# A gated cross-attention and feed-forward block: three pieces of work put elsewhere in the order of ScalarE and VectorE

### What is the reference?

```python
def reference(x, ctx_512, g_xattn, g_ffn, Wq, w_kc_q, w_kc_kv, W_qr, W_kr, Wo, wq_gate, s_gate, ...):
    # x (4, 512, 512), context (4, 64, 128); H = 16 heads, K = 128, D_CQ = 384, R = 64, HID = 1408
    x = x + tanh(g_xattn[0]) * xattn(layernorm(x), ctx_512, ...)
    x = x + tanh(g_ffn[0]) * ffn(layernorm(x), ...)
    return x

def xattn(hidden_q, kv_c, Wq, w_kc_q, w_kc_kv, W_qr, W_kr, Wo):
    q_hk = (hidden_q @ Wq.T).reshape(b, s, H, K)
    q_big = einsum('bshk,hkq->bshq', q_hk, w_kc_q)
    kv_rope = kv_c * cos[None] + rotate_half(kv_c) * sin[None]
    q_r = einsum('bshq,hqr->bhsr', q_big, W_qr)
    k_r = einsum('bld,hdr->bhlr', kv_rope, W_kr)
    attn = softmax(einsum('bhsr,bhlr->bhsl', q_r, k_r), axis=-1)
    ctx_c = einsum('bhsl,bld->bhsd', attn, kv_rope)
    ctx_lat = einsum('bhsd,hkd->bshk', ctx_c, w_kc_kv)
    return ctx_lat.reshape(b, s, H * K) @ Wo.T

def ffn(x, wq_gate, s_gate, wq_up, s_up, wq_down, s_down):
    # qlinear: W = (wq - 128.0) * scale[:, None]; x @ W.T
    return qlinear(silu(qlinear(x, wq_gate, s_gate)) * qlinear(x, wq_up, s_up), wq_down, s_down)
```

### What does the change do?

Four things are done.

- ScalarE copies the pair products `t2` (parts 2 and 3) before the first square of Wq; the second, third and fourth square now come behind `v` 9, 11 and 12 (before: two squares ahead of the copies, the others behind `v` 9 and 11).
- The transposed rows of the fourth tile (n = 3) get a place of their own in `work`, as the third tile's had. Their DMA waits for the last `v` and no more for the scores of the tile two before it. As that place is also half of the odd tiles' transposed probabilities, the probabilities of the second tile now wait for the scores of the fourth.
- ScalarE makes the fourth tile's rows between the two halves of the first tile's exponential, and not behind them.
- On VectorE the thirteenth tile's residual (`residual(NT - 4)`) comes ahead of the last tile's feed-forward sums, and the weight flag behind them.

```diff
@@ buffers
-        third_xt = work[:, 5120:5632].bitcast(FP16).rearrange("p (s c t) -> p s c t", s=2, c=DCH)
+        first_homes = {n: work[:, 5120 + (n - 2) * 512:5632 + (n - 2) * 512].bitcast(FP16)
+                       .rearrange("p (s c t) -> p s c t", s=2, c=DCH) for n in (2, 3)}
@@ transpose_rows (SP)
                 sp.wait_ge(x_lo_ready, n + 1)
-                if n == 2:
+                if n in first_homes:
                     sp.wait_ge(v_filled, 2 * PAIRS)
                 elif n >= 2:
                     sp.wait_ge(scores_ready, n - 1)
-                dst = third_xt if n == 2 else xt[:, m]
+                dst = first_homes.get(n, xt[:, m])
@@ transpose_probabilities (SP)
                 if t == 1:
-                    sp.wait_ge(scores_ready, 3)
+                    sp.wait_ge(scores_ready, 4)
@@ ScalarE, folding
             act.wait_ge(v_scales_ready, 2)
-            squares_of(wq, wq_loaded, WQ_PARTS, 0)
-            squares_of(wq, wq_loaded, WQ_PARTS, 1)
             copy_t2(2)
             copy_t2(3)
+            squares_of(wq, wq_loaded, WQ_PARTS, 0)
             for v in range(PAIRS, 2 * PAIRS):
                 first_part_of_v(v)
-                if v in (PAIRS + 1, PAIRS + 3):
-                    squares_of(wq, wq_loaded, WQ_PARTS, 2 + (v - PAIRS - 1) // 2)
+                if v in (PAIRS + 1, PAIRS + 3, PAIRS + 4):
+                    squares_of(wq, wq_loaded, WQ_PARTS, (PAIRS + 1, PAIRS + 3, PAIRS + 4).index(v) + 1)
@@ ScalarE, exponentials(0)
                     for n, shifted, ready in ((0, half_shifted_ready, half_exp_ready),
                                               (1, shifted_ready, exp_ready)):
+                        if n == 1:
+                            rows(LAG, LAG, LAG % 2)
                         act.wait_ge(shifted, 1)
@@ ScalarE, loop over tiles
-                if i + LAG < NT:
+                if 1 <= i < NT - LAG:
                     later_rows(i + LAG)
@@ VectorE, loop over tiles
                 if i == NT - 1:
-                    weight_flag()
+                    residual(NT - 4)
                 if i >= NT - TPB:
                     sums_of_duo_rows(i - (NT - TPB))
-
-            residual(NT - 4)
+            weight_flag()
             residual(NT - 3)
@@ scores_of (PE)
-                x_t = third_xt if isinstance(i, int) and i == 2 else xt[:, m]
+                x_t = first_homes.get(i, xt[:, m]) if isinstance(i, int) else xt[:, m]
```

### Where does the old version spend its time?

The page is one execution under the profiler, slowest core; times in us unless marked ns, Lnnn a source line. Parts: engine busy times, 40 slices in busy tenths (PEclk is TensorE's granted clock), DMA queues, the critical chain, the costliest instruction groups (busy, mean ns, idle before and its releaser), DMA issues.

```text
span 466.4 us, 6497 instructions
## 1 busy us (share of the span) xinstructions
PE 457.9 (98%) x2218; PEld 224.5 (48%) x2218; DVE 333.2 (71%) x511; ACT 262.7 (56%) x350; POOL 254.0 (54%) x277
## 2 busy tenths in 40 slices
PE   8999999999999999999999999999999999999997
PEld 5734488544444444444444444444444444444444
DVE  1678898774898877879888777776553777776233
ACT  2687968525446535477572666767750666674000
POOL 0000004278766478779985689976641688876000
PEclk9999999999999999999999999999999999999999
DMA  7996033484569767667775000000795000000111
GB/s 267 422 369 259 0 93 112 137 248 91 112 166 196 158 165 159 137 172 157 137 143 84 1 0 2 1 1 1 162 185 142 9 0 1 1 1 1 67 46 67
DMA packets 88336, 52.17 MB, mean 112 GB/s; under 512 B 80112, under 2 KB 80624, under 8 KB 86768
## 3 DMA queue, kind: packets, MB, share of 16 engines
q1 hardware_dynamic: 88016, 51.61, 42.5%
q10 hardware_dynamic: 288, 0.16, 0.1%
HBM read 28.16 MB, written 4.19 MB: 69 GB/s over the span
## 4 chain that ended last, share of the span: by engine, by line
PE 90%; ACT 3%; DMA 2%; DVE 2%; issue 1%; SPq 1%; ACTq 0%; DVEq 0%
PE psum L1708 29%; PE psum L1737 16%; PE psum L1688 16%; PE psum L1658 15%; PE psum L1617 6%; PE psum L1567 3%; ACT g_region L885 2%; PE psum L1531 2%; DMA work<-x_parts 1%; PE psum L1543 1%; PE psum L1650 1%; PE psum L1518 1%; ACT v_region L907 1%; DMA v_region<-x_rows 1%; PE psum L1524 1%
## 5 line engine op out<-in xcount | busy, mean ns | idle before, releaser
L1708 PE MATMUL psum<-v_region,g_region 128*128 128x512 f16 x544 | 123.3, 379 | 0.9 <-issue 0.9
L1688 PE MATMUL psum<-v_region,work 128*128 (+1 forms) x384 | 85.3, 379 | 0.8 <-DVE x_res L1330 0.8
L1708 PEld LDWEIGHTS psum<-v_region,g_region 128*128 128x128 f16 x544 | 53.1, 98 | 65.3 <-issue 1.3
L1658 PE MATMUL psum<-g_region,work 128*128 (+1 forms) x360 | 80.0, 379 | 0.9 <-DMA work<-x_parts 0.9
L1688 PEld LDWEIGHTS psum<-v_region,work 128*128 128x128 f16 x384 | 37.5, 98 | 45.8 <-issue 1.0
L1737 PE MATMUL psum<-g_region,v_region 128*128 128x512 f16 (+1 forms) x246 | 56.2, 360 | 0.0
L1658 PEld LDWEIGHTS psum<-g_region,work 128*128 128x128 f16 x360 | 35.1, 98 | 43.8 <-DMA work<-x_parts 1.4
L727 POOL TENSOR_TENSOR spare<-work,spare 128x1024 f16<-128x1024 f32 x16 | 34.1, 2131 | 15.1 <-ACT spare L966 15.0
L1486 DVE TENSOR_TENSOR psum<-psum,down_row 128x512 f32<-128x512 f32 x15 | 10.5, 700 | 41.2 <-PE psum L1737 41.2
L856 POOL TENSOR_TENSOR work<-work 128x512 f32<-128x512 f32 x22 | 28.0, 1275 | 16.2 <-ACT work L1071 16.2
L1737 PEld LDWEIGHTS psum<-g_region,v_region 128*128 128x128 f16 x246 | 24.1, 98 | 24.5
(11 more groups left out here) (164 smaller groups left out, 767.9 us busy)
## 6 DMA issues: line engine op xcount, KB each, us to landing
work<-in_wffn SPq DMA_DIRECT2D x15, 512.0 KB, 4.5
v_region<-in_wo SPq DMA_DIRECT2D x4, 1024.0 KB, 16.3
x_res<-in_wq SPq DMA_DIRECT2D x4, 1024.0 KB, 14.9
out<-spare SPq DMA_DIRECT2D x15, 256.0 KB, 2.0
g_region<-in_wkcq SPq DMA_DIRECT2D x4, 768.0 KB, 16.2
x_res<-in_x SPq DMA_DIRECT2D x3, 1024.0 KB, 5.0
g_region<-in_wqr SPq DMA_DIRECT2D x4, 384.0 KB, 14.9
g_region<-in_wkckv SPq DMA_DIRECT2D x1, 1024.0 KB, 6.8
```

Source lines behind the costliest of these rows:

```text
L1658: last = nc.tensor.matmul(scores_ps(k)[:, n * 512:(n + 1) * 512], x_t[:, sx, c, :], g_at(sy, c, b, n), start=c == 0 and sx + sy == 0, stop ...
L1688: last = nc.tensor.matmul(out_ps(k), pt[:, m, sx, q, :], v_at(q, sy, b), start=q == 0 and sx + sy == 0, stop=q == PAIRS - 1 and sx == 1)
L1708: last = nc.tensor.matmul(ps, blocks(w, c), operand(o, sx, c), start=begin and c == 0 and (sx, w) == terms[0], stop=end and c == 1 and (sx ...
```

### How fast was the old version?

| | before |
|---|---|
| median of 3 runs | 468.57 us (468.05 to 468.98) |
| the profiled execution's own time | 468.17 us |
| its span in the profile | 466.4 us |
| PE busy | 457.9 us (98%), 2218 matmuls |
| DVE busy | 333.2 us (71%) |
| ACT busy | 262.7 us (56%) |
| POOL busy | 254.0 us (54%) |
| granted clock, mean | 1.0 |

### Did it help?

Change in run time: +0.87%.

The changed kernel takes 472.25 us (median of 6 runs, 471.86 to 473.99) where the kernel before takes 468.57 us: the ratio is 1.0087, with a 95% interval of 1.0069 to 1.0105. It is slower by some 3.7 us, and lies outside the range that was given.

The account below looks back on a forecast made before the run. TensorE, busy for 98% of the span, was taken to bound the kernel, so only its few waits counted. The terms -0.3 - 0.9 + 1.7 = +0.5 us gave 469.1 us, range 467.9 to 470.3 us.

Parts of the forecast that it names:

- the copies: First stage, ScalarE's pair-product copies ahead of the squares: VectorE's low part starts at 55.14 us, not 55.50; 0.3 us won.
- the fourth tile: Transpose of the fourth tile's rows: it can start about 3 us sooner, so TensorE's whole 0.9 us wait goes.
- the late flag: End of attention: flag at 243.07 us, fifteenth tile's attention at 243.8, not 242.22; 1.6 us lost, +1.7 in the sum.
- reading the flag into a register: TensorE, ahead of transposing the last probabilities: reading the flag costs perhaps 0.2 us more.
- strongest way to a slower time: Late copies delay the feed-forward's first operands, or over 2 us idle costs TensorE clock: 470.5 us; slower by over 0.2%: 0.34.
- The residual ahead: VectorE, end of attention: the 0.82 us wait ahead of the fifteenth tile's attention goes, already taken off the 1.6 us lost.

### Why was the prediction wrong?

**The main cause.** The changed kernel is 3.7 us slower (472.25 us against 468.57 us, ratio 1.0087) because VectorE's weight flag now comes last in its work at the end of the attention, while TensorE still waits for that flag ahead of the last tile's transposes. TensorE stands idle for 4.0 us there, and its next twelve matmuls then run at half the clock. With the old order of VectorE alone put back the kernel took 468.67 us, the time of before. With the new order kept, and TensorE's wait moved behind the fifteenth tile's attention, it took 467.70 us. So VectorE's new order does no harm by itself: the loss comes from the place where TensorE waits for the flag.

**Where the forecast missed.** It was +0.5 us, made up of -0.3 us for the copies, -0.9 us for the fourth tile and +1.7 us for the late flag. The two profiled executions are 4.1 us apart: -0.14 us up to the first scores, +0.66 us from there to the thirteenth tile's attention, and +3.60 us from there to the feed-forward. So two steps failed: in these traces the late flag costs 1.9 us more than forecast, and the stretch with the fourth tile 1.6 us more.

**That the late flag would hold up TensorE** was forecast and came true. The order of pieces on VectorE was added up rightly: I had the flag at 243.07 us and it came at 243.64 us, in a trace in which VectorE was 0.57 us behind the other at that point.

**The size of it is the first step that failed.** The prediction put the cost of this part at 1.7 us: TensorE's transpose right after the flag, the attention behind it 1.6 us late, and perhaps 0.2 us more for reading the flag into a register, of which the sum took half. No row stood behind those 0.2 us. From the start of the thirteenth tile's attention to the feed-forward the traces show 3.6 us more, 24.04 us before and 27.64 us after. It is made up of three terms:

- The fifteenth tile's attention begins 14.96 us after that start, and not 12.22: +2.74 us against the 1.6 us forecast. Between the writing of the flag (243.64 us) and the first matmul (245.04 us) lie 1.40 us, in which TensorE's program only reads the flag into a register; the trace has 0.85 us for the load itself and 0.17 and 0.03 us for two register instructions behind it. The trace of the kernel before had such a read too: flag written at 239.78 us, load 0.48 us, transpose at 240.79 us, 1.01 us after the flag. There it ran under the matmuls of the attention, which ended at 240.52 us, so TensorE stood idle for only 0.27 us, and I took the read for nearly nothing. Once the flag came last, no matmul was left to cover it. Why the load itself takes 0.85 us here and 0.48 us there stays open.
- The twelve matmuls take 4.44 us and not 2.75: +1.69 us. After the idle 4.0 us the granted clock is 0.50, 1.2 GHz, until about 249 us. The prediction had this only as its strongest way to a slower time. It was no side case, for the idle stretch followed from its own sum. With 15 matmuls that nothing uses put into the wait, the twelve took 2.75 us and the kernel 470.51 us (ratio 1.0041 in place of 1.0087, some 2 us); in the traces that stretch went from 27.64 to 26.43 us, so 1.2 us of the 3.6 us is the clock's. By the Trainium skill, "TensorE: Matmul & The Clock Gate", Part 1, TensorE's default state is the throttled one and activity releases it; this trace agrees, with 1.00 before the wait, 0.50 after it and 1.00 again by 250 us.
- Ahead of the feed-forward the kernel before stood for 0.85 us, the changed one for 0.02 us: -0.83 us. The profile names no releaser for that wait, and the forecast did not touch it. In the kernel with the 15 matmuls it was 0.47 us, which is why the trace gives back 1.2 us there and not 1.7 us. What it waits for stays open.

**The fourth tile was forecast to win 0.9 us; it won nothing.** This is the second step that failed. It assumed that a transpose issued 3 us sooner also lands sooner. It was issued 3.06 us sooner, right behind 2 MB of x and 1 MB of weights, took 9.67 us in place of 5.93 us, and landed 0.68 us later. TensorE's wait grew from 0.87 to 1.69 us, and in the four traces of other kernels with the same issue order it is 1.3 to 1.9 us. With the transpose put ahead of those loads (and VectorE's old order) the wait was gone, and the kernel took 468.04 us against 468.67 us with the loads ahead. These 0.6 us are not clear of the scatter of the runs (ratios 0.9981 to 1.0000 and 0.9987 to 1.0013). More was not won because the next transpose, of the first tile's probabilities, then took 8.52 us behind the same loads and made TensorE wait 1.0 us. The DMA engines were equally full at that time before and after the change, so an earlier issue behind the same loads brought nothing: a DMA share of 0.99 and 414 GB/s from 92 to 96 us before, 1.00 and 407 GB/s after (the last two columns of the windows, before first).

```profile
92.00:96.00 4.00, 4.00 (x20) 1.82 (x19) 3.52 (x12) 0.64 (x2) 3.16 (x3) 1.00 0.99 414
```

```profile
92.00:96.00 4.00, 4.00 (x20) 1.84 (x19) 3.52 (x12) 1.06 (x1) 2.83 (x3) 1.00 1.00 407
```

In "DMA: Bandwidth & Descriptors", section "Issuing engines are not separate DMA queues", the Trainium skill says that DMAs started by ScalarE, SyncE or GpSimd all run on the same 16 DMA engines and interleave there; the trace agrees in so far as loads and transposes, all issued by SyncE here, held each other up.

That it landed even later than before is not settled: the first tile's probabilities, whose transpose is now issued at 96.92 us, 2.4 us sooner than before, are then in flight beside it, but no run took them away.

**The copies ahead of the squares were forecast to win 0.3 us.** The first scores begin at 83.50 us in place of 83.64, 0.14 us sooner. It is no proof: in the profiled executions of the experiments, whose program is the same up to there, that moment lies between 82.64 and 84.08 us. In the stage itself the 0.6 us wait for ScalarE's copy went, and TensorE's two waits for `v`'s low parts, 0.34 and 0.54 us, came to nearly the sum of the two waits of before (0.60 and 0.34 us). ScalarE had the same work up to that point and only the order was new, as the prediction said, but VectorE's low part, forecast to start at 55.14 us in place of 55.50, started at 55.36 us, also 0.14 us sooner and not 0.36. With VectorE's old order put back, these parts and the fourth tile together left the time at a ratio of 1.000 (0.9987 to 1.0013).

**The residual ahead** was taken to save the wait of 0.8 us, and this came true: that wait is in no trace with the new order. With TensorE's wait for the flag moved out of the way the kernel took 467.70 us, and 468.67 us with VectorE's old order, 1 us apart. It is also faster than the kernel before (ratio 0.9986, 0.9977 to 0.9996).

### What carries over to other kernels?

When a piece of work is moved back on one engine, look up every semaphore that it raises and where each waiting engine stands in its program: a flag that only decides a branch should be waited for as late as that branch allows, behind work that does not need it. When a forecast leaves TensorE idle for some microseconds, price the matmuls behind the gap at the lower clock too, from a row at that level, and add the time that the waiting engine takes from the semaphore to its first useful instruction, which the trace of the kernel before already holds, even where matmuls under way cover it. A DMA issued sooner lands sooner only if the DMA engines have room at that time; read what was issued just ahead of it, and move the bulk transfers or expect the next small one to pay.

### What did the hardware show beyond that?

- Reading one word from SBUF into a register of TensorE held the program for 1.0 us from the flag's write to the next matmul in the kernel before, and for 1.4 to 1.5 us in the three kernels where the flag came last and TensorE waited right there (the load itself 0.48 us, and 0.85 to 0.93 us). Matmuls that were already handed over hid it, for as long as they lasted: with 15 wide matmuls that ran on for 0.65 us behind the flag's write TensorE still stood 0.80 us; with the read moved behind the fifteenth tile's attention it did not stand at all.
- A transpose took 1.23 us to issue where the DMA engines had room (the next row transpose, at 107.44 us), and 4.96 us when it was issued right behind the loads: the issuing queue was held up, too, and not only the data.
- In the kernel with 42 narrow matmuls in the wait, TensorE stood 1.98 us in the feed-forward, in the middle of a product and without a semaphore to wait for. From the first product of the feed-forward to the end that kernel took 214.5 us, and each of the six other kernels 212.3 to 212.4 us. So its time was useless for the question that it was meant to answer, though not its trace.
